# Joint far products through a PSUM bank, with a buffer of their own for the far rows

**Trace summary.** One profiled execution on the slowest core, in us unless ns is written; L12 is line 12 of the kernel. 1 busy time (PEld: TensorE's weight loads), 2 busy tenths in 40 slices (PEclk: granted clock), 3 DMA queues, 4 the chain that ended last, 5 costly groups with the idle time before them and its releaser, 6 DMA issues.

```text
span 905.2 us, 13631 instructions
## 1 busy us (share of the span) xinstructions
PE 854.2 (94%) x3540; PEld 663.1 (73%) x3540; DVE 773.2 (85%) x2345; ACT 669.0 (74%) x2238; POOL 721.4 (80%) x452
## 2 busy tenths in 40 slices
PE   0799979999999999999999999999999999999998
PEld 0367768777777777777778867777787777778874
DVE  0459989889988999889989898889998898989783
ACT  2197768777778868778788768778887776888752
POOL 6789968988888878988889878998787676777770
PEclk9999989999999999999999999999999999999999
DMA  8763331242421522242420533224312424200000
GB/s 193 156 146 79 85 67 38 53 103 64 93 62 30 116 55 62 62 101 62 96 60 6 104 83 72 61 62 101 72 35 50 100 62 91 59 1 1 0 1 1
DMA packets 57651, 62.21 MB, mean 69 GB/s; under 512 B 23044, under 2 KB 48484, under 8 KB 53477
## 3 DMA queue, kind: packets, MB, share of 16 engines
q1 hardware_dynamic: 52997, 58.75, 28.8%
q0 software_dynamic: 4096, 2.11, 1.6%
q10 hardware_dynamic: 480, 0.49, 0.2%
HBM read 52.65 MB, written 3.15 MB: 62 GB/s over the span
## 4 chain that ended last, share of the span: by engine, by line
PE 78%; DVE 12%; issue 5%; ACT 2%; POOL 2%; DMA 1%; SPq 0%; ACTq 0%; DVEq 0%
PE vec_sums L812 11%; PE act_sums L812 11%; PE vec_sums L813 11%; PE vec_sums L814 11%; PE act_sums L814 11%; PE act_sums L813 11%; DVE cur L689 8%; PE ps L794 6%; DVE joint L630 2%; POOL emb L273 2%; PE ps L799 1%; ACT scaled L469 1%; PE ps L798 1%; PE ps L797 1%; DMA x_shift<-x_rows 1%
## 5 line engine op out<-in xcount | busy, mean ns | idle before, releaser
L469 ACT ACTIVATE scaled<-act_sums,xs 128x128 f32<-128x128 f32 x2048 | 585.8, 374 | 176.4 <-PE act_sums L814 172.5
L689 DVE SCALAR_TENSOR_TENSOR cur<-vec_sums,xs,cur 128x128 f32<-128x128 f32 x1920 | 521.6, 342 | 61.9 <-PE vec_sums L814 61.8
L285 POOL TENSOR_TENSOR scaled<-scaled 128x1024 f32<-128x1024 f32 x192 | 462.8, 2411 | 112.4 <-ACT scaled L469 104.4
L812 PE MATMUL vec_sums<-w_lo,cur_hi 128*128 128x512 f32 x512 | 230.0, 449 | 17.6 <-DVE cur L689 17.4
L812 PE MATMUL act_sums<-w_lo,cur_hi 128*128 128x512 f32 x512 | 203.5, 397 | 2.9 <-DVE cur_lo L636 1.5
L814 PE MATMUL vec_sums<-w_hi,cur_lo 128*128 128x512 f32 x512 | 201.5, 394 | 0.0
L813 PE MATMUL vec_sums<-w_hi,cur_hi 128*128 128x512 f32 x512 | 201.4, 393 | 0.0
L814 PE MATMUL act_sums<-w_hi,cur_lo 128*128 128x512 f32 x512 | 201.3, 393 | 0.0
L813 PE MATMUL act_sums<-w_hi,cur_hi 128*128 128x512 f32 x512 | 201.1, 393 | 0.0
L273 POOL DMA_INDIRECT emb<-table,ids_sb x128 | 127.9, 999 | 34.3 <-issue 25.5
L812 PEld LDWEIGHTS vec_sums<-w_lo,cur_hi 128*128 128x128 f32 x512 | 97.4, 190 | 55.0 <-DVE cur L689 30.2
(11 more groups left out here) (87 smaller groups left out, 492.9 us busy)
## 6 DMA issues: line engine op xcount, KB each, us to landing
x_shift<-x_rows SPq DMA_DIRECT2D x128, 256.0 KB, 4.8
x_four<-x_rows SPq DMA_DIRECT2D x124, 64.0 KB, 1.9
far<-joint SPq DMA_DIRECT2D x84, 64.0 KB, 2.0
x_far<-x_rows SPq DMA_DIRECT2D x65, 64.0 KB, 4.8
x_rows<-xt SPq DMA_DIRECT2D x21, 128.0 KB, 2.2
emb<-table,ids_sb POOLq DMA_INDIRECT x128, 2.5
scaled<-w SPq DMA_DIRECT2D x4, 512.0 KB, 6.6
wt<-W_top SPq DMA_DIRECT2D x2, 512.0 KB, 5.2
```

The lines of the kernel that those rows point to most:

```text
L285: nc.gpsimd.tensor_tensor(total, total, halves[:, n], ALU.add).then_inc(part_added, 1)
L469: last = nc.scalar.activation(scaled[:, p % 2, q, e % 2, i * MAPS:(i + 1) * MAPS], act_sums[:, j % ACT_BANKS, i * MAPS:(i + 1) * MAPS], AC ...
L689: nc.vector.scalar_tensor_tensor(out=cur1[:, c % 2, e, :], in0=vec_sums[:, unit % VEC_BANKS, i * MAPS:(i + 1) * MAPS], scalar=factor(c, QU ...
L812: nc.tensor.matmul(bank, hi, w1_lo[:, maps], start=True, stop=False)
```

**Old kernel.**

- median of 3 runs: 906.24 us (906.2 to 906.52)
- profiled execution: its time, its span: 906.95 us, 905.2 us
- PE / DVE / ACT / POOL busy: 854.2 / 773.2 / 669.0 / 721.4 us
- mean granted TensorE clock: 0.991 of full speed
- 25 us stretches from 80 to 855 us with a granted clock under 1.00: 105:130 at 0.86; 330:355, 530:555 and 730:755 at 0.93
- chain that ended last, by engine: PE 78%, DVE 12%, issue 5%, ACT 2%, POOL 2%, DMA 1%
- TensorE waits on DMA for the first embedding rows: 25.3 us, once

**Reference program.**

```python
# B, F, D = 512, 32, 32; two layers of 128 maps
x0 = prev = stack(table rows)                        # (B, 32, 32), f32
for W in (filter_0, filter_1):                       # (1024, 128), (4096, 128)
    z = einsum('bhd,bmd->bhmd', x0, prev).reshape(B, h * m, D)
    prev = relu(einsum('bpd,pn->bnd', z, W[0]))
    outs.append(prev)
pooled = sum(concatenate(outs, axis=1), axis=-1)     # (B, 256)
h = relu(concatenate([pooled, dense_ctx], 1) @ W_top1 + b_top1)
y = relu(h @ W_top2 + b_top2) @ W_top3
```

**Modification.** The joint far rows get a buffer `x_joint` instead of reusing `x_far`. ScalarE copies one side of them into the bank `ps_four`; VectorE multiplies the other side by it and writes the product over it in the bank; the high copy and the remainder read it there. The product moves from group 4 to group 3 of the step, the remainder from 6 to 4, and ScalarE's copy of the next strip's factor into `ps_four` from slot 9 to 11 in these steps. In steps 0 and 1 the first tile's far high copy moves from slot 7 to 4 and its remainder from group 4 to 2.

```diff
--- before.py
+++ after.py
@@ -79,8 +79,10 @@
 TURN_SLOT = 7
 EARLY_TURN_SLOT = 2
 TOP_SLOTS = (7, 8, 10, 12)
-FAR_HIGH_SLOT = 7
-JOINT_HIGH_SLOT = 12
+FAR_HIGH_SLOT = 4
+JOINT_FACTOR_SLOT = 7
+JOINT_HIGH_SLOT = 9
+JOINT_FOUR_SLOT = 11
 XS_SLOTS = (1, 5, 9, 15)
 FOUR_SLOT = 9
 FIRST_FOUR_SLOTS = (8, 12)
@@ -134,6 +136,7 @@
         w0_hi = sb("w0_hi", [P, SPLIT, MAPS], F32R)
         w0_lo = sb("w0_lo", [P, SPLIT, MAPS], F32R)
         z_far = sb("z_far", [P, COLS])
+        x_joint = sb("x_joint", [P, 2, COLS])
         joint = sb("joint", [P, 2, COLS], F32R)
         far = sb("far", [FAR_ROWS, PER_TILE, COLS], F32R)
         cur0_hi = sb("cur0_hi", [P, CUR, COLS], F32R)
@@ -195,6 +198,7 @@
         z_ready = sem("z_ready")
         far_in = [sem(f"far_in{s}") for s in range(2)]
         joint_in = sem("joint_in")
+        joint_factor_ready = sem("joint_factor_ready")
         z_far_ready = sem("z_far_ready")
         w0_split_high = sem("w0_split_high")
         w0_split = sem("w0_split")
@@ -260,6 +264,11 @@
 
             return a + 1 if a < PER_TILE else PER_TILE + a // PER_TILE
 
+        def joint_in_step(a):
+
+            t, k = divmod(a + 3, PER_TILE)
+            return t if k == 0 and 0 < t < TILES else None
+
         def turn_bank(first, last):
             return act_sums[:, 0] if (first, last) == (0, 1) else ps0[:] if first else ps_four[:]
 
@@ -346,11 +355,12 @@
 
             def load_joint(t):
 
-                sp.wait_ge(z_far_ready, far_count(t * PER_TILE - 1))
+                if t > 1:
+                    sp.wait_ge(z_far_ready, far_count(t * PER_TILE - 1))
                 at = x_rows[t * PER_TILE, 0:1, :]
                 for side in range(2):
                     for e in range(BLOCKS):
-                        sp.dma_start(x_far[e * FIELDS:(e + 1) * FIELDS, side].rearrange("p (k c) -> p k c", c=P),
+                        sp.dma_start(x_joint[e * FIELDS:(e + 1) * FIELDS, side].rearrange("p (k c) -> p k c", c=P),
                                      bass.AP(at.tensor, at.offset + side * SHIFTS * COLS + e * P,
                                              [[COLS, FIELDS], [(FIELDS + SHIFTS) * COLS, PER_TILE], [1, P]]),
                                      ).then_inc(joint_in, DMA)
@@ -475,6 +485,8 @@
                 s = a % 2
                 if turned_in(a - 3) is not None:
                     act.wait_ge(x_copied, turned_in(a - 3) + 2)
+                if joint_in_step(a - 3) is not None:
+                    act.wait_ge(far_ready, far_count(a))
                 act.wait_ge(four_in[s], (a // 2 + 1) * FOUR_DMAS * DMA)
                 act.wait_ge(z_ready, PIECES * a)
                 nc.scalar.copy(ps_four[:], x_four[:, s]).then_inc(four_ready, 1)
@@ -490,12 +502,18 @@
                 act.wait_ge(z_ready, PIECES * a + 2 + t)
                 nc.scalar.copy(z_hi[:, t], ps0[:]).then_inc(z_hi_ready, 1)
 
+            def joint_factor(t):
+
+                act.wait_ge(joint_in, t * JOINT_DMAS * DMA)
+                act.wait_ge(z_ready, PIECES * PER_TILE * t)
+                nc.scalar.copy(ps_four[:], x_joint[:, 1]).then_inc(joint_factor_ready, 1)
+
             def joint_high(t):
 
                 act.wait_ge(z_far_ready, far_count(t * PER_TILE))
                 if t > 1:
                     act.wait_ge(far_spread, (t - 1) * SPREAD_DMAS * DMA)
-                nc.scalar.copy(joint[:, 0], z_far[:]).then_inc(far_hi_ready, 1)
+                nc.scalar.copy(joint[:, 0], ps_four[:]).then_inc(far_hi_ready, 1)
 
             def step(a):
                 turn = turned_in(a)
@@ -509,13 +527,16 @@
                         copy_x(turn)
                     if slot == (FAR_HIGH_SLOT if a >= 0 else FIRST_FAR_HIGH_SLOT) and a + 2 < PER_TILE:
                         far_high(a + 2)
-                    if slot == JOINT_HIGH_SLOT and PER_TILE <= a + 3 < STRIPS and (a + 3) % PER_TILE == 0:
-                        joint_high((a + 3) // PER_TILE)
                     if slot in SPLIT_HIGH_SLOTS and PLAIN_STRIPS <= a + 2 < STRIPS:
                         split_high(a + 2, SPLIT_HIGH_SLOTS.index(slot))
+                    if slot == JOINT_FACTOR_SLOT and joint_in_step(a) is not None:
+                        joint_factor(joint_in_step(a))
+                    if slot == JOINT_HIGH_SLOT and joint_in_step(a) is not None:
+                        joint_high(joint_in_step(a))
                     if a == -1 and slot in FIRST_FOUR_SLOTS:
                         copy_four(1 + FIRST_FOUR_SLOTS.index(slot))
-                    if a >= 0 and slot == FOUR_SLOT and a + 3 < STRIPS:
+                    four_slot = FOUR_SLOT if joint_in_step(a) is None else JOINT_FOUR_SLOT
+                    if a >= 0 and slot == four_slot and a + 3 < STRIPS:
                         copy_four(a + 3)
                     if a == STRIPS - 1 and slot == EARLY_TURN_SLOT:
                         act.wait_ge(pooled1_turned, 1)
@@ -621,13 +642,12 @@
 
             def joint_product(t):
 
-                dve.wait_ge(joint_in, t * JOINT_DMAS * DMA)
-                dve.wait_ge(far_ready, far_count(t * PER_TILE - 1))
-                nc.vector.tensor_tensor(z_far[:], x_far[:, 0], x_far[:, 1], ALU.mult).then_inc(z_far_ready, 1)
+                dve.wait_ge(joint_factor_ready, t)
+                nc.vector.tensor_tensor(ps_four[:], x_joint[:, 0], ps_four[:], ALU.mult).then_inc(z_far_ready, 1)
 
             def joint_low(t):
                 dve.wait_ge(far_hi_ready, far_count(t * PER_TILE))
-                nc.vector.scalar_tensor_tensor(out=joint[:, 1], in0=z_far[:], scalar=1.0, in1=joint[:, 0].bitcast(F32),
+                nc.vector.scalar_tensor_tensor(out=joint[:, 1], in0=ps_four[:], scalar=1.0, in1=joint[:, 0].bitcast(F32),
                                                op0=ALU.mult, op1=ALU.subtract).then_inc(far_ready, 1)
 
             def take_cur0(a):
@@ -712,10 +732,14 @@
                             product(a + 2, 1)
                         if m == 2:
                             product(a + 2, 2)
+                        if m == (2 if a >= 0 else 4) and a + 2 < PER_TILE:
+                            far_low(a + 2)
                         if m == 3 and a + 2 >= PLAIN_STRIPS:
                             split_low(a + 2, 1)
-                        if m == 4 and a + 2 < PER_TILE:
-                            far_low(a + 2)
+                        if m == 3 and joint_in_step(a) is not None:
+                            joint_product(joint_in_step(a))
+                        if m == 4 and joint_in_step(a) is not None:
+                            joint_low(joint_in_step(a))
                         if m == 6:
                             if a >= 1:
                                 add1(a - 1)
@@ -729,10 +753,6 @@
                         add1(a - 1)
                     if m == 5 and a == STRIPS - 1:
                         add1_half(0)
-                    if m == 4 and PER_TILE <= a + 3 < STRIPS and (a + 3) % PER_TILE == 0:
-                        joint_product((a + 3) // PER_TILE)
-                    if m == 6 and PER_TILE <= a + 3 < STRIPS and (a + 3) % PER_TILE == 0:
-                        joint_low((a + 3) // PER_TILE)
                     if m == 4 and a > PER_TILE and a % PER_TILE == 1:
                         sum_dims1(a // PER_TILE - 1)
 
```

**Outcome.** Faster: a run takes 3.0% less time than it did.

The changed kernel takes 879.44 us (median of 4 runs, 879.08 to 879.83) against 906.38 us (4 runs) before: a ratio of 0.9699, 95% interval 0.9682 to 0.9716. The profiled execution has a span of 878.0 us against 905.2 us, 27.2 us less, and its granted clock is 1.00 throughout, against a mean of 0.991.

What follows compares the result with a forecast made beforehand. TensorE sets the pace and loses time waiting for VectorE: 17.4 us of waits plus 3.5 and 5.3 us of lost clock make 26.2 us off 906.2, giving 880; with half a microsecond for remaining stalls, 880.5 us, range 875 to 888.

Steps and rivals of the forecast that it cites:

- What bounds the kernel: Once per tile, making joint far products, TensorE finds no free `vec_sums` bank; seven steps hold nearly all of 17.4 us.
- The clock: Lower granted clock after some stalls, 0.86 in the first's stretch and 0.93 in three others: 3.5 and 5.3 us more.
- The price per tile: Joint product and remainder take 2.44 and 2.48 us, would take 0.69 each; VectorE regains 3.5 us against a 2.0 us stall.
- Why the operations are slow: Joint product and remainder are slow from reading two f32 operands in SBUF; same shapes with one in PSUM take 0.69 us.
- That the operand in PSUM brings the gain: An operand of each joint operation in PSUM gives VectorE 3.5 us per tile; the change also parts them from group six.
- The first stall: Of 4.7 us in the first step, 3.5 come from the two operations, the rest from the far remainder two groups sooner.
- The hand-overs: Two added between ScalarE and VectorE may hold VectorE some tenths; the 0.6 us ScalarE copy per tile costs nothing itself.
- The way to 924 us: VectorE waits at three `ps_four` hand-overs, loses 6 us against 3.5 gained; stalls grow 2.5 us in seven steps; slower: 0.03.

**Why the prediction was right.**

It forecast 880.5 us in 875 to 888 and faster; measured were 879.44 us. The sum held, and so did its path: VectorE's two joint far operations take too long, the chain is late, TensorE waits, and the clock falls behind some of the waits. Why the two take so long, and which part of the change ends the stalls, it had in part wrong. The figure can't tell the difference: the same kernel with both operands in SBUF took 880.53 us, so the number would have come out as well without the reason that the prediction gave. That part was luck.

- **What bounds the kernel.** The prediction said that TensorE sets the pace and loses 17.4 us, once per tile, waiting for VectorE's chain. Seven steps held 16.6 of them. The waits went to 0.3 us, and TensorE's share of the chain that ended last rose from 78% to 94%.
- **The clock.** It counted 8.8 us of half clock behind the stalls (3.5 + 5.3). The mean granted clock went from 0.991 to 1.00 of a 905 us span, which is 8.1 us. The size was right.
- **The main cause.** The remainder of the joint far product, with both operands in SBUF and in group 6 of the step, met a GpSimd addition of 2.4 us: it took 2.2 to 2.9 us where 0.7 is its own, ended about 0.55 us after the addition, and TensorE started again 1.87 us after that, having waited 2.0 us (4.7 in the first such step). With the new places, both operands in SBUF and this one operation back in group 6 it took 2.91 us and the kernel 902.13 us; two groups earlier it took 0.81 us and the kernel 880.53 us. With the additions narrowed to 224 ns and nothing else changed in the kernel before, product and remainder took 0.68 + 0.73 us and the kernel 879.64 us, against 906.67.
- **The price per tile.** The prediction counted 2.44 + 2.48 - 2 x 0.69 = 3.5 us for the two operations against a stall of 2.0. The sizes are read rightly. But the product's share did not count for the stall: in the kernel before the product was 1.34 us long in one tile and 2.54 to 2.83 in five others, and TensorE waited 2.0 us in all six.
- **Why the operations are slow.** It named the operands in SBUF, from rows with one operand in PSUM (0.69 us), and not GpSimd. Another VectorE row of the kernel before, the sums `acc<-cur,acc` with both inputs in SBUF and the same shape, averages 0.70 us.
- **That the operand in PSUM brings the gain.** The prediction drew its whole 3.5 us per tile from it and named the new groups only in passing. With the new groups and both operands in SBUF nearly the whole gain was there (880.53 us): the remainder then starts just before an addition ends. The operand in PSUM has its own effect, as the remainder takes 0.68 us in the changed kernel even with additions running all around it; that it would be enough in the old groups was not tried. With 2.2 us of other VectorE work behind the remainder in its new group the kernel took 907.54 us, but there another operation, `acc<-cur`, ran into an addition as well and took 2.3 us instead of 0.4 in six tiles, so this does not price the 2.2 us.
- **The first stall.** It said that 3.5 of the 4.7 us come from the two joint operations and the rest from running the first tile's far remainder earlier, which "stays slow". That remainder fell from 2.85 to 0.68 us, since no addition was under way in its new group. But with it put back late the changed kernel took 878.95 us, so the rest did not need it. Alone in the kernel before, the earlier far remainder is worth 5.8 us (906.67 to 900.86): the first stall falls from 4.7 to 2.0 us, as in the other tiles, and the half clock behind it gets shorter (0.93 of full speed from 105 to 130 us against 0.86). Part of the 4.7 us the prediction did not have: `acc<-cur` waited for an addition in this step too and took 2.28 us, and 0.47 with the far remainder early.
- **The hand-overs.** They were to cost some tenths of a microsecond, and ScalarE, read as busy 19 of 25 us (it is 13.9 to 18.4 in the stretches that it named, 19.5 on average from 80 to 880 us), was to have room for the copy. No wait was booked to the three new ones. The later factor copy shows as 6.6 us before VectorE's products in place of 4.4, about 0.3 us in each of seven steps, and TensorE does not wait for it. The way to 924 us, three waits for ScalarE in one step, did not occur.

**What to carry to other kernels.**

Where a VectorE instruction takes several times what the same shape takes elsewhere in the trace, look at what GpSimd runs beside it. If its end follows the end of a GpSimd instruction by the same time again and again (0.54 to 0.56 us here), its length is a wait. Compare it with rows of the same operands before blaming the operands. An operand in PSUM took the wait away even beside running additions; another place took it away by the phase of the two engines, and such a phase can be lost, as 2.2 us of added work showed. An engine that is 85% busy on average can still be the bound in one step of a period: compare the windows of that step, not the totals. And where a change moves several things, test each alone: here one operation, moved by two groups, made 902.13 - 880.53 = 21.6 us. A filler that is to cost a given time can push other instructions into waits, so look at their rows before its price is read off.

**What was not expected.**

- A move of two groups, without any change of operands, took VectorE's remainder from 2481 to 810 ns, in all seven tiles (801 to 822 ns). At this operation the two engines kept their phase through the whole run.
- Stalls of the same 2.0 us were followed by a lower granted clock in some tiles and not in others: in the kernel before, three of six, and the stretch from 205 to 230 us kept 1.00. With the far remainder early, the mean clock was 0.991 in the profiled execution at 903.73 us, and 0.994 in the three others at 900.32 to 901.32. The time of a kernel with such stalls scatters by some microseconds for this reason.
- Work of 2.2 us per tile, added to VectorE in a kernel whose TensorE had waited only 0.3 us for it, cost 27 us in seven tiles (880.53 to 907.54), 3.9 us a tile. In six tiles it drew a second delay of 1.9 us behind it, since `acc<-cur` then met a GpSimd addition; in the seventh, without that and with a short product, TensorE waited 0.5 us.
